# Low parts of the weights subtracted by GpSimd in place of VectorE in an eight-core stack of attention layers

## The chip, the cores and the metric

One Trainium2 chip, all 8 cores. Each core runs the same program on 4 of the 32 sequences; nothing is exchanged between cores. The metric is the device time of the slowest core in microseconds (us).

## What is computed

Four blocks, one behind the other, on x (32 sequences of 112 tokens, 256 features) with a context of 375 tokens: L0 is cross-attention with ternary weights; L1 is masked self-attention, masked cross-attention and a mixture of 8 experts; L2 is cross-attention and a feed-forward layer; L3 is causal self-attention, cross-attention and a feed-forward layer. Every attention has 16 heads of 16 features. Cut to what matters:

```
q, k, v = norm(x) @ wq + bq, src @ wk + bk, src @ wv + bv
a = softmax(q k^T / 4 + mask) v
x = x + a @ wo + bo
x = x + gelu(norm(x) @ w1 + b1) @ w2 + b2        # F2, F3
```

Products are made in split precision: an operand is rounded to the matmul type as a high part, and what is left (operand minus high part) is the low part. A product is then three matmuls, high x high, high x low and low x high. The low parts of the weights are what this case is about.

## The kernel before

**Stages.** `prepare` (0 to 27 us) loads and makes ternary weights. The first `layers` call (27 to 311 us) runs the group L0, L1S, L1C; `experts` (311 to 526 us) the mixture; the second `layers` call (526 us to the end) runs L2, F2, L3S, L3C, F3. Within a group the unit of work is one layer for one sequence. Units are numbered through: in the first group 0 to 3 are L0, 4 to 7 L1S, 8 to 11 L1C; in the second 0 to 3 are L2, 4 to 7 F2, 8 to 11 L3S, 12 to 15 L3C, 16 to 19 F3.

**Order.** Each engine runs a list written out by hand in `ORDERS`, one per group and engine. A word such as `K0.12` is stage K, part 0, unit 12. An engine does its words strictly in that order and waits at each for what it needs; so a late word holds up everything behind it on its engine. TensorE's list interleaves several units.

**The stages named later.** W: high part of a weight on ScalarE (L949, L926 for feed-forward) and low part on VectorE (L1046, L1025), four pieces per layer. For attention a piece is one 128x512 matrix in the order K, V, Q, O; for feed-forward it is half of w1 or w2, 128x1024. The first use of each piece on TensorE waits for its low part. CS on GpSimd: the context's high part (cast, L898) and low part (L900); the K and V products of a cross layer wait for it. STAT on GpSimd: bias row added to x (L906), or mask made additive (L912); STAT on VectorE: normalised x (L1057, L1054). XL, QL, OL on VectorE: low parts of x, q and the attention's output (L1152, L1146, L1158); QH: q's high part (L1143). S: scores on TensorE (L1305), their row maxima on VectorE (L1104, L1095, L1100), two PSUM banks, so each side waits for the other. NMD, NM, NMS: negated maxima (L1115), their transpose, their copy into the stacked q (L1120, L1013). T: scores transposed (L1331), exponentials on ScalarE (L1000). RS on VectorE: Newton steps for the next norm (L255, L258), instructions on one column.

**The SyncE queue.** SyncE issues all transfers of a group in one list. KD, QD write a unit's k and q to scratch (after KL, QL); KR, QR read them back stacked (kS, qS), after KD, QD landed; S of that unit waits for both. CL loads context. WL, WX load the next layer's weights into the one staging tile `attn_w` and wait until all low parts of the weights in it have been made:

```
elif st == "WL":
    if k:
        sp.wait_ge(*sg.after("fw_lo", un, 2))
    elif un.before(B).layer.ffn:
        sp.wait_ge(*sg.after("fw_lo", un.before(B)))
    else:
        sp.wait_ge(*sg.after("w_lo", un.before(B)))
```

Of the kernel before, what the change touches and what calls it, by code (L numbers as in the profile page):

```python
# [330 lines left out]
def prepare(nc, t, m, sg):  # L331
# [4 lines left out]
    with ExitStack() as st:  # L336
# [147 lines left out]
        "pool": """VC0.0 STAT0.0 STAT0.1 CS0.1 STAT0.2 STAT0.3 STAT0.4 STAT0.5 CS0.2 CS0.3 STAT0.6 STAT0.7 CS0.8 STAT0.8  # L484
            CS0.9 STAT0.9 CS0.10 STAT0.10 CS0.11 STAT0.11""",
# [18 lines left out]
            BN0.0 S11.1 S12.1 S13.1 S14.1 S15.1 NMD1.1 OL0.0 NMS1.1 OX0.0 KL0.3 RS0.0 S0.2 RS1.0 S1.2 KL1.3 W0.4  # L504
            RS2.0 S2.2 RS3.0 S3.2 RS4.0 S4.2 RS5.0 S5.2 RS6.0 S6.2 RS7.0 S7.2 RS8.0 NMD0.2 RS9.0 S8.2 NMS0.2 RS10.0
            S9.2 BR0.1 RS11.0 BN0.1 STAT0.4 S10.2 W1.4 W2.4 S11.2 S12.2 S13.2 OL0.1 S14.2 S15.2 S0.3 NMD1.2 S1.3
            XL0.4 S2.3 S3.3 S4.3 OX0.1 AMB0.4 RS0.1 QS0.4 NMS1.2 QH0.4 RS1.1 QL0.4 RS2.1 KL0.4 RS3.1 S5.3 RS4.1 S6.3
            RS5.1 S7.3 RS6.1 NMD0.3 RS7.1 S8.3 NMS0.3 RS8.1 S9.3 RS9.1 S10.3 RS10.1 S11.3 RS11.1 S12.3 STAT0.5 BR0.2
            S13.3 BN0.2 S14.3 S15.3 XL0.5 NMD1.3 S0.4 QS0.5 OL0.2 QH0.5 NMS1.3 QL0.5 S1.4 KL0.5 NMD0.4 S2.4 NMS0.4
            OX0.2 S3.4 RS0.2 NMD1.4 RS1.2 AMB0.5 RS2.2 AMB0.6 NMS1.4 RS3.2 RS4.2 RS5.2 BR0.3 RS6.2 BN0.3 RS7.2 MM0.6  # L510
            RS8.2 RS9.2 ANS0.6 RS10.2 ANM0.6 RS11.2 S0.5 STAT0.6 OL0.3 S1.5 BR0.4 NMD0.5 XL0.6 NMS0.5 W3.4 BN0.4 S2.5
            OX0.3 QS0.6 RS0.3 QH0.6 RS1.3 QL0.6 RS2.3 OL0.4 RS3.3 S3.5 KL0.6 NMD1.5 RS4.3 OX0.4 NMS1.5 RS5.3 AMB0.7
            RS6.3 RS7.3 RS8.3 MM0.7 RS9.3 RS10.3 ANS0.7 RS11.3 RS0.4 STAT0.7 RS1.4 ANM0.7 RS2.4 RS3.4 BR0.5 RS4.4
            BN0.5 RS5.4 XL0.7 RS6.4 RS7.4 RS8.4 RS9.4 RS10.4 OL0.5 RS11.4 QS0.7 STAT0.8 QH0.7 QL0.7 OX0.5 S0.6 S1.6
            KL0.7 NMD0.6 W0.8 NMS0.6 W1.8 W2.8 XL0.8 S2.6 S3.6 KL0.8 NMD1.6 KL1.8 NMS1.6 RS0.5 AMB0.8 MM0.8 RS1.5
            RS2.5 ANS0.8 RS3.5 S0.7 S1.7 QS0.8 NMD0.7 QH0.8 RS4.5 QL0.8 NMS0.7 RS5.5 S2.7 RS6.5 S3.7 RS7.5 NMD1.7
            RS8.5 BR0.6 RS9.5 BN0.6 RS10.5 ANM0.8 KL0.9 NMS1.7 RS11.5 KL1.9 STAT0.9 OL0.6 MM0.9 AMB0.9 OX0.6 ANS0.9
            RS0.6 XL0.9 RS1.6 ANM0.9 RS2.6 RS3.6 RS4.6 RS5.6 RS6.6 RS7.6 QS0.9 S0.8 QH0.9 S1.8 QL0.9 S2.8 S3.8 S4.8
            S5.8 S6.8 BR0.7 RS8.6 BN0.7 S7.8 KL0.10 NMD0.8 S8.8 KL1.10 OL0.7 NMS0.8 S9.8 S10.8 RS9.6 S11.8 S12.8
            RS10.6 S13.8 S14.8 S15.8 RS11.6 NMD1.8 STAT0.10 OX0.7 W3.8 NMS1.8 S0.9 S1.9 S2.9 XL0.10 S3.9 S4.9 S5.9  # L520
            MM0.10 S6.9 ANS0.10 S7.9 RS0.7 NMD0.9 RS1.7 AMB0.10 QS0.10 NMS0.9 QH0.10 S8.9 S9.9 QL0.10 RS2.7 ANM0.10
            S10.9 S11.9 S12.9 S13.9 S14.9 RS3.7 S15.9 RS4.7 NMD1.9 RS5.7 BR0.8 NMS1.9 KL0.11 RS6.7 BN0.8 KL1.11 RS7.7
            AMB0.11 RS8.7 RS9.7 RS10.7 RS11.7 OL0.8 STAT0.11 S0.10 S1.10 MM0.11 S2.10 XL0.11 ANS0.11 S3.10 S4.10
            OX0.8 QS0.11 S5.10 QH0.11 S6.10 QL0.11 S7.10 S8.10 NMD0.10 S9.10 NMS0.10 S10.10 S11.10 S12.10 BR0.9
            S13.10 S14.10 BN0.9 S15.10 RS0.8 NMD1.10 RS1.8 ANM0.11 OL0.9 NMS1.10 RS2.8 RS3.8 OX0.9 S0.11 S1.11 S2.11
            S3.11 S4.11 S5.11 S6.11 S7.11 S8.11 NMD0.11 RS4.8 S9.11 NMS0.11 S10.11 S11.11 S12.11 S13.11 BR0.10 S14.11
            BN0.10 S15.11 RS5.8 NMD1.11 RS6.8 RS7.8 NMS1.11 OL0.10 RS8.8 RS9.8 RS10.8 RS11.8 RS0.9 RS1.9 OX0.10 RS2.9
# [34 lines left out]
        "pool": """VC0.0 STAT0.0 STAT0.1 STAT0.2 CS0.1 STAT0.3 CS0.2 CS0.3 STAT0.4 STAT0.5 STAT0.6 STAT0.7 STAT0.8 STAT0.9  # L562
            STAT0.10 STAT0.11 CS0.12 STAT0.12 CS0.13 STAT0.13 CS0.14 STAT0.14 CS0.15 STAT0.15 STAT0.16 STAT0.17
            STAT0.18 STAT0.19""",
# [19 lines left out]
            QL0.0 STAT0.2 XL0.1 QS0.1 STAT0.3 XL0.2 W0.4 KL0.1 KL1.1 QH0.1 W1.4 QL0.1 CN0.3 CN1.3 CN2.3 QS0.2 XL0.3  # L584
            S0.0 S1.0 S2.0 S3.0 S4.0 S5.0 S6.0 QH0.2 QL0.2 KL0.2 S7.0 KL1.2 NMD0.0 S8.0 S9.0 S10.0 NMS0.0 S11.0 S12.0
            S13.0 S14.0 S15.0 QS0.3 NMD1.0 NMS1.0 W2.4 S0.1 S1.1 QH0.3 S2.1 QL0.3 W3.4 S3.1 S4.1 S5.1 S6.1 S7.1 S8.1
            NMD0.1 BR0.0 BN0.0 KL0.3 S9.1 KL1.3 S10.1 NMS0.1 S11.1 S12.1 S13.1 S14.1 S15.1 OL0.0 NMD1.1 OX0.0 NMS1.1
            RS0.0 W0.8 RS1.0 RS2.0 RS3.0 RS4.0 RS5.0 S0.2 S1.2 S2.2 S3.2 S4.2 S5.2 RS6.0 S6.2 S7.2 S8.2 NMD0.2 RS7.0
            S9.2 S10.2 S11.2 NMS0.2 S12.2 S13.2 S14.2 S15.2 BR0.1 NMD1.2 BN0.1 NMS1.2 RS8.0 W1.8 S0.3 S1.3 S2.3 RS9.0
            RS10.0 S3.3 S4.3 STAT0.4 S5.3 S6.3 S7.3 S8.3 NMD0.3 S9.3 S10.3 S11.3 NMS0.3 S12.3 XL0.4 S13.3 S14.3 OL0.1  # L590
            W2.8 S15.3 OX0.1 NMD1.3 RS0.1 NMS1.3 RS1.1 RS2.1 RS3.1 RS4.1 RS5.1 RS6.1 RS7.1 RS8.1 RS9.1 RS10.1 BR0.2
            STAT0.5 BN0.2 XL0.5 HB0.4 OL0.2 OX0.2 HB1.4 RS0.2 HL0.4 RS1.2 RS2.2 RS3.2 RS4.2 HL1.4 BR0.3 RS5.2 BN0.3
            RS6.2 HB0.5 RS7.2 HB1.5 RS8.2 RS9.2 OL0.3 RS10.2 STAT0.6 OX0.3 RS0.3 W3.8 RS1.3 RS2.3 RS3.3 XL0.6 RS4.3
            RS5.3 RS6.3 RS7.3 OX0.4 RS8.3 RS9.3 RS10.3 RS0.4 HL0.5 STAT0.7 HL1.5 RS1.4 RS2.4 RS3.4 RS4.4 RS5.4 RS6.4
            RS7.4 RS8.4 RS9.4 RS10.4 XL0.7 STAT0.8 OX0.5 HB0.6 HB1.6 RS0.5 RS1.5 HL0.6 RS2.5 RS3.5 HL1.6 RS4.5 RS5.5
            RS6.5 RS7.5 RS8.5 RS9.5 RS10.5 STAT0.9 XL0.8 OX0.6 RS0.6 RS1.6 RS2.6 RS3.6 RS4.6 RS5.6 RS6.6 RS7.6 KL0.8
            QS0.8 RS8.6 QH0.8 RS9.6 QL0.8 HB0.7 HB1.7 RS10.6 XL0.9 STAT0.10 HL0.7 HL1.7 QS0.9 KL0.9 QH0.9 QL0.9
            XL0.10 OX0.7 RS0.7 S0.8 RS1.7 S1.8 RS2.7 NMD0.8 RS3.7 RS4.7 RS5.7 RS6.7 KL0.10 RS7.7 S2.8 RS8.7 S3.8
            RS9.7 NMD1.8 RS10.7 NMS0.8 STAT0.11 NMS1.8 QS0.10 S0.9 QH0.10 S1.9 QL0.10 NMD0.9 S2.9 S3.9 NMS0.9 NMD1.9
            BR0.8 BN0.8 NMS1.9 XL0.11 OL0.8 W0.12 OX0.8 RS0.8 KL0.11 RS1.8 QS0.11 RS2.8 QH0.11 RS3.8 QL0.11 RS4.8  # L600
            S0.10 RS5.8 RS6.8 S1.10 RS7.8 NMD0.10 RS8.8 RS9.8 W1.12 RS10.8 BR0.9 STAT0.12 BN0.9 W2.12 S2.10 NMS0.10
            XL0.12 KL0.12 KL1.12 S3.10 NMD1.10 OL0.9 NMS1.10 QS0.12 S0.11 QH0.12 OX0.9 QL0.12 RS0.9 S1.11 RS1.9
            NMD0.11 RS2.9 S2.11 RS3.9 NMS0.11 RS4.9 S3.11 RS5.9 NMD1.11 RS6.9 RS7.9 RS8.9 RS9.9 RS10.9 STAT0.13
            NMS1.11 BR0.10 BN0.10 XL0.13 KL0.13 KL1.13 QS0.13 OL0.10 QH0.13 S0.12 QL0.13 S1.12 S2.12 OX0.10 S3.12
            RS0.10 RS1.10 RS2.10 RS3.10 RS4.10 S4.12 S5.12 S6.12 S7.12 S8.12 NMD0.12 S9.12 RS5.10 BR0.11 RS6.10
            BN0.11 KL0.14 RS7.10 S10.12 KL1.14 RS8.10 NMS0.12 RS9.10 S11.12 RS10.10 S12.12 STAT0.14 S13.12 S14.12
            S15.12 S0.13 NMD1.12 XL0.14 S1.13 NMS1.12 S2.13 S3.13 S4.13 OL0.11 QS0.14 S5.13 QH0.14 OX0.11 QL0.14
            S6.13 S7.13 RS0.11 NMD0.13 RS1.11 S8.13 RS2.11 S9.13 RS3.11 S10.13 RS4.11 NMS0.13 RS5.11 S11.13 RS6.11
            W3.12 RS7.11 S12.13 RS8.11 S13.13 RS9.11 S14.13 RS10.11 S15.13 STAT0.15 NMD1.13 BR0.12 BN0.12 KL0.15
            NMS1.13 KL1.15 S0.14 S1.14 XL0.15 S2.14 S3.14 QS0.15 QH0.15 S4.14 QL0.15 S5.14 S6.14 W0.16 S7.14 S8.14  # L610
            NMD0.14 OL0.12 S9.14 S10.14 S11.14 NMS0.14 S12.14 S13.14 OX0.12 W1.16 S14.14 S15.14 RS0.12 NMD1.14 BR0.13
# [1138 lines left out]
```

## Time and profile before

| | us |
|---|---|
| median of 3 runs | 870.32 |
| the runs | 869.48, 870.32, 878.96 |
| the profiled execution: its own time | 867.95 |
| its span on core 3, the slowest | 866.2 |
| spans of the 8 cores | 849.9 to 866.2 |
| TensorE busy (matmul) | 712.8 (82%) |
| VectorE busy | 541.9 (63%), 1571 instructions |
| ScalarE busy | 433.8 (50%) |
| GpSimd busy | 83.7 (10%), 82 instructions |

The profile is of one execution on its slowest core. In its rows PE is TensorE, PEld its weight loads, DVE VectorE, ACT ScalarE, POOL GpSimd, SPq the SyncE queue. A time in brackets behind an instruction is the idle time of its engine just before it and what ended that. The chain of waits is followed back from the last instruction to what released each step.

### The profile page before, as it was taken

The page shows a single profiled execution, that of the slowest core. Times are in us where ns is not written, and L with a number is a line of the kernel's source. Part 1 is how long each engine was busy: PE and PEld are TensorE (multiplying, and loading weights), DVE is VectorE, ACT ScalarE, POOL GpSimd, SP SyncE. Part 2 cuts the span into 40 slices and gives each one's busy share as a digit, 9 for nine tenths or more (in the row PEclk, how much of TensorE's full clock was granted, in tenths as well). Part 3 has the DMA queues.
Part 4 walks back from the last instruction along what each step waited for, and adds up shares of the span by engine and source line. Part 5 has one row for each costly group of instructions (what it writes and reads, how often), then busy time and mean ns, then how long its engine had stood idle before and what let it go on. Part 6 is the DMA issues. An engine that isn't in the chain of part 4 may idle for free. (4 is left out here: it accounts for less than half of the span.)

```text
span 866.2 us, 15895 instructions; the slowest of 8 cores (849.9 to 866.2 us)
## 1 busy us (share of the span) xinstructions
PE 712.8 (82%) x5746; PEld 622.2 (72%) x5746; DVE 541.9 (63%) x1571; ACT 433.8 (50%) x935; POOL 83.7 (10%) x82
## 2 busy tenths in 40 slices
...
GB/s 162 209 159 151 141 76 82 99 88 175 167 156 128 14 65 118 115 99 116 115 115 98 50 1 93 214 177 171 49 2 58 120 84 133 162 122 155 74 2 22
DMA packets 87149, 93.89 MB, mean 108 GB/s; under 512 B 56488, under 2 KB 81440, under 8 KB 83616
## 3 DMA queue, kind: packets, MB, share of 16 engines
...
## 5 line engine op out<-in xcount | busy, mean ns | idle before, releaser
L1305 PE MATMUL psum<-kS,qS 128*112 128x376 f32 (+1 forms) x384 | 125.7, 400 | 54.7 <-DMA qS<-q_scratch 32.4
L1305 PEld LDWEIGHTS psum<-kS,qS 128*112 128x112 f32 x384 | 68.7, 211 | 80.3 <-DMA qS<-q_scratch 34.5
L1331 PE MATMUL psum<-qS,kS 128*125 128x224 f32 (+1 forms) x448 | 96.1, 317 | 9.5 <-DVE qS L1120 3.8
L1331 PEld LDWEIGHTS psum<-qS,kS 128*125 128x125 f32 (+1 forms) x448 | 76.2, 203 | 26.2 <-DVE qS L1120 8.5
L1104 DVE TENSOR_REDUCE L2mx<-psum 112x1 f32<-112x375 f32 x128 | 66.2, 542 | 39.9 <-PE psum L1305 38.4
L181 PE MATMUL psum<-MOEw2H,MOEhH 128*112 128x256 f32 x288 | 81.2, 282 | 3.8 <-DVE x_all L1567 3.8
L181 PE MATMUL psum<-MOEw2L,MOEhH 128*112 128x256 f32 x288 | 80.9, 281 | 0.0
L181 PE MATMUL psum<-MOEw2H,MOEhL 128*112 128x256 f32 x288 | 80.8, 281 | 0.0
L1000 ACT ACTIVATE L2P<-psum 125x448 f32<-125x448 f32 (+1 forms) x112 | 57.0, 544 | 35.5 <-PE psum L1331 23.4
L1471 ACT ACTIVATE MOEhf<-psum 128x448 f32<-128x448 f32 x72 | 39.9, 554 | 68.9 <-PE psum L181 65.0
L1000 ACT ACTIVATE L0P<-psum 125x448 f32<-125x448 f32 (+1 forms) x112 | 57.0, 545 | 28.1 <-PE psum L1337 20.2
L1100 DVE CUSTOM_DVE_ANT_0 L0junk<-psum,L0mb 112x112 f32<-112x112 f32 (+1 forms) x128 | 47.2, 404 | 21.2 <-PE psum L1305 20.9
L1579 DVE TENSOR_TENSOR MOEhL<-MOEhf,MOEhH 128x448 fp32r<-128x448 f32 x72 | 44.2, 622 | 25.8 <-ACT MOEhH L1471 25.8
L181 PE MATMUL psum<-MOEhnH,MOEw1H 128*128 128x448 f32 x144 | 54.1, 375 | 4.6 <-DVE MOEhnL L1511 4.6
L181 PEld LDWEIGHTS psum<-MOEw2H,MOEhH 128*112 128x112 f32 x288 | 50.5, 175 | 4.8 <-DVE x_all L1567 4.7
L181 PE MATMUL psum<-MOEhnL,MOEw1H 128*128 128x448 f32 x144 | 53.7, 373 | 0.0
L181 PE MATMUL psum<-MOEhnH,MOEw1L 128*128 128x448 f32 x144 | 53.5, 372 | 0.0
L181 PEld LDWEIGHTS psum<-MOEw2L,MOEhH 128*112 128x112 f32 x288 | 50.5, 175 | 0.2
L181 PEld LDWEIGHTS psum<-MOEw2H,MOEhL 128*112 128x112 f32 x288 | 50.4, 175 | 0.0
L1104 DVE TENSOR_REDUCE L0mx<-psum 112x1 f32<-112x375 f32 x64 | 33.4, 542 | 26.4 <-PE psum L1305 25.6
L906 POOL TENSOR_TENSOR x_all<-x_all,row 112x256 f32<-112x256 f32 x24 | 25.4, 1057 | 178.9 <-DVE L2xn L1057 174.5
L1471 ACT ACTIVATE MOEhH<-psum 128x448 fp32r<-128x448 f32 x72 | 39.7, 551 | 0.0
...
## 6 DMA issues: line engine op xcount, KB each, us to landing
...
```

The lines of the kernel that those rows point to most:

```text
L181: ins = pe.matmul(out, lhsT[a], rhs[b], start=first and n == 0, stop=last and n == 2)
L906: pool.tensor_tensor(x[:, un.n, :], x[:, un.n, :], y.row(m, "b2" if y.ffn else "bo", S), ALU.add)\
L1000: act.activation(P[0:y.KS, i, kt, 4 * quad:4 * quad + 4, :], PS[0:y.KS, k % 2, 0:4 * S].rearrange("p (j s) -> p j s", j=4), ACT.Exp)\
L1100: ins = dve.tensor_tensor_reduce(out=junk[:, k % 2, j * y.KEYS:(j + 1) * y.KEYS], in0=sc, in1=mb[:, un.par, 0:y.KEYS], scale=1.0, scalar=- ...
L1104: ins = dve.reduce_max(mx[:, h:h + 1], sc, AX.X)
L1305: ins = pe.matmul(PS[0:S, 2 + k % 2, n * y.KP:(n + 1) * y.KP], qS[:, un.par, h // 2, h % 2, :], kS[:, un.par, h // 2, 0:y.KP], start=n == ...
L1331: ins = pe.matmul(PS[0:y.KS, k % 2, 2 * S * n:2 * S * (n + 1)], kS[:, un.par, j, kt * y.KS:(kt + 1) * y.KS], qS[:, un.par, j, :, :], start ...
L1471: ins = act.activation(dst, PS[:, k % 4, 0:TOK], ACT.Silu)
L1579: dve.tensor_tensor(hT[1][:, k, :], hf[:, k % 2, :], hT[0][:, k, :].bitcast(F32), ALU.subtract)\
```

## The change

All weight pieces from the second layer of each group on (units 4 and 8 in the first group; 4, 8, 12, 16 in the second) have their low part subtracted by GpSimd. Pieces of the groups' first layers stay on VectorE. The waits, tiles and semaphores are the same; ScalarE's, TensorE's and SyncE's lists are unchanged. VectorE's lists lose these words and are otherwise the same. GpSimd's lists gain them:

```diff
-        "pool": """VC0.0 STAT0.0 STAT0.1 CS0.1 STAT0.2 STAT0.3 STAT0.4 STAT0.5 CS0.2 CS0.3 STAT0.6 STAT0.7 CS0.8 STAT0.8
-            CS0.9 STAT0.9 CS0.10 STAT0.10 CS0.11 STAT0.11""",
+        "pool": """VC0.0 STAT0.0 STAT0.1 CS0.1 STAT0.2 STAT0.3 STAT0.4 STAT0.5 CS0.2 CS0.3 W0.4 W1.4 W2.4 STAT0.6 W3.4
+            STAT0.7 CS0.8 W0.8 W1.8 W2.8 STAT0.8 CS0.9 STAT0.9 CS0.10 W3.8 STAT0.10 CS0.11 STAT0.11""",
...
-        "pool": """VC0.0 STAT0.0 STAT0.1 STAT0.2 CS0.1 STAT0.3 CS0.2 CS0.3 STAT0.4 STAT0.5 STAT0.6 STAT0.7 STAT0.8 STAT0.9
-            STAT0.10 STAT0.11 CS0.12 STAT0.12 CS0.13 STAT0.13 CS0.14 STAT0.14 CS0.15 STAT0.15 STAT0.16 STAT0.17
-            STAT0.18 STAT0.19""",
+        "pool": """VC0.0 STAT0.0 STAT0.1 STAT0.2 CS0.1 STAT0.3 CS0.2 W0.4 W1.4 W2.4 W3.4 CS0.3 STAT0.4 W0.8 W1.8 W2.8
+            STAT0.5 STAT0.6 W3.8 STAT0.7 STAT0.8 STAT0.9 STAT0.10 STAT0.11 W0.12 W1.12 W2.12 CS0.12 STAT0.12 CS0.13
+            STAT0.13 CS0.14 W3.12 STAT0.14 CS0.15 STAT0.15 W0.16 W1.16 W2.16 W3.16 STAT0.16 STAT0.17 STAT0.18
+            STAT0.19""",
...
+                elif st == "W" and y.ffn:
+                    pool.wait_ge(*sg.after("fw_hi", un, k + 1))
+                    staged, hi, lo = wide_weight(("w1", "w2")[k // 2], k % 2)
+                    pool.tensor_tensor(lo, staged, hi.bitcast(F32), ALU.subtract).then_inc(sg["fw_lo"], 1)
+                elif st == "W":
+                    pool.wait_ge(*sg.after("w_hi", un, k + 1))
+                    i = W_ORDER[k]
+                    pool.tensor_tensor(wl[:, i, :, :], m["w"][:, i, :, :], wh[:, i, :, :].bitcast(F32), ALU.subtract)\
+                        .then_inc(sg["w_lo"], 1)
```

## Rows read from the trace of the kernel before

**Rows 1.** The chain that ended last, its shares by engine:

```profile
PE 21%; DMA 6%; SPq 4%; DVE 3%; ACT 3%; issue 2%; ACTq 0%; DVEq 0%
```

**Rows 2.** Waits of TensorE: us in total, times, longest:

```profile
PE psum L1305 <- DMA qS<-q_scratch: 32.4, 9, 10.7
...
PE psum L1305 <- DVE L2mx L1104: 4.3, 15, 0.5
```

**Rows 3.** Busy time by engine in one stretch, core 3:

```profile
714.00:801.00 87.00, 71.38 (x643) 60.77 (x642) 61.27 (x159) 46.75 (x109) 13.23 (x12) 0.88 0.71 143
```

**Rows 4.** Groups by shape on VectorE: busy us, mean ns, idle before:

```profile
L1046 DVE TENSOR_TENSOR L0wl<-attn_w,L0wh 128x512 fp32r<-128x512 f32 x12 | 8.8, 758 | 0.0
L1046 DVE TENSOR_TENSOR L2wl<-attn_w,L2wh 128x512 fp32r<-128x512 f32 x12 | 8.1, 684 | 2.2 <-ACT L2wh L949 2.2
...
L258 DVE SCALAR_TENSOR_TENSOR root<-root 112x1 f32<-112x1 f32 x56 | 10.1, 180 | 1.1
...
L1025 DVE TENSOR_TENSOR L2w1L<-attn_w,L2w1H 128x1024 fp32r<-128x1024 f32 x4 | 4.9, 1217 | 0.8 <-ACT L2w1H L926 0.7
L1025 DVE TENSOR_TENSOR L2w2L<-attn_w,L2w2H 128x1024 fp32r<-128x1024 f32 x4 | 4.9, 1214 | 1.0 <-ACT L2w2H L926 1.0
```

**Rows 5.** GpSimd in order of time: start, length in us, line, tiles:

```profile
23.47 1.73 POOL L364 TENSOR_TENSOR attn_w<-attn_w,tern 128x512 f32<-128x512 f32 x1 [3.70 <-DVE tern L360]
...
554.06 1.65 POOL L900 TENSOR_TENSOR cL<-w2f,cH 128x750 fp32r<-128x750 f32 x1
...
632.19 0.73 POOL L906 TENSOR_TENSOR x_all<-x_all,row 112x256 f32<-112x256 f32 x1 [11.95 <-DVE L2xn L1057]
```

**Rows 6.** In order of time, 713 to 718 us, several engines:

```profile
713.35 1.15 ACT L949 ACTIVATE L2wh<-attn_w 128x512 fp32r<-128x512 f32 x2 [2.25 <-PE psum L181]
713.42 0.81 POOL L898 CAST cH<-ctx 128x750 fp32r<-128x750 f32 x1 [25.59 <-PE psum L181]
...
714.31 1.97 POOL L900 TENSOR_TENSOR cL<-ctx,cH 128x750 fp32r<-128x750 f32 x1
...
714.69 1.60 DVE L258 SCALAR_TENSOR_TENSOR rs<-root 112x1 f32<-112x1 f32 x1
...
716.38 0.36 DVE L1057 TENSOR_SCALAR L2xn<-x_all,mv,rs 112x256 f32<-112x256 f32 x1
...
717.11 0.66 PE L181 MATMUL psum<-cH,L2wh 128*128 128x376 f32 x1
```

**Rows 7.** In order of time, 578 to 600 us, four engines:

```profile
578.01 1.06 ACT L926 ACTIVATE L2w2H<-attn_w 128x1024 fp32r<-128x1024 f32 x1
...
580.82 0.38 DVE L1146 TENSOR_TENSOR L2qHL<-L2qf,L2qHL 128x224 fp32r<-128x224 f32 x1
...
581.56 2.49 SPq L859 DMA_DIRECT2D q_scratch<-L2qHL  x4
...
587.51 0.46 SPq L871 DMA_DIRECT2D kS<-k_scratch  x1
...
599.12 0.40 PE L1305 MATMUL psum<-kS,qS 128*112 128x376 f32 x1 [3.17 <-issue]
```

**Rows 8.** In order of time, 619 to 623 us, three engines:

```profile
619.51 0.73 POOL L906 TENSOR_TENSOR x_all<-x_all,row 112x256 f32<-112x256 f32 x1 [34.38 <-DVE L2xn L1057]
...
621.77 0.22 DVE L1115 TENSOR_SCALAR nmx<-L2mx,L2amb 112x16 f32<-112x16 f32 x1
...
622.51 0.43 PE L1305 MATMUL psum<-kS,qS 128*112 128x376 f32 x1 [0.18 <-DVE L2mx L1104]
```

**Rows 9.** In order of time, first group, VectorE and the score matmuls:

```profile
118.35 0.40 PE L1305 MATMUL psum<-kS,qS 128*112 128x376 f32 x1 [2.99 <-issue]
...
191.61 2.22 DVE L1046 TENSOR_TENSOR L0wl<-attn_w,L0wh 128x512 fp32r<-128x512 f32 x2
...
201.41 0.97 PE L1305 MATMUL psum<-kS,qS 128*112 128x112 f32 x4 [1.44 <-issue]
```

**Rows 10.** In order of time, 558 to 574 us, SyncE queue and ScalarE:

```profile
558.18 0.45 SPq L842 DMA_DIRECT2D attn_w<-ffn_w_dram  x1
561.65 0.33 SPq L869 DMA_DIRECT2D kS<-k_scratch  x1
...
573.60 1.06 ACT L926 ACTIVATE L2w2H<-attn_w 128x1024 fp32r<-128x1024 f32 x1
```

More of the change, by code:

```diff
@@ L503 @@
             NMD1.0 NMS1.0 S0.1 S1.1 QH0.3 S2.1 S3.1 S4.1 S5.1 S6.1 S7.1 QL0.3 NMD0.1 S8.1 S9.1 NMS0.1 S10.1 BR0.0
[L504 to L527, printed above, removed]
@@ new lines @@
+            BR0.1 RS11.0 BN0.1 STAT0.4 S10.2 S11.2 S12.2 S13.2 OL0.1 S14.2 S15.2 S0.3 NMD1.2 S1.3 XL0.4 S2.3 S3.3
+            S4.3 OX0.1 AMB0.4 RS0.1 QS0.4 NMS1.2 QH0.4 RS1.1 QL0.4 RS2.1 KL0.4 RS3.1 S5.3 RS4.1 S6.3 RS5.1 S7.3 RS6.1
+            NMD0.3 RS7.1 S8.3 NMS0.3 RS8.1 S9.3 RS9.1 S10.3 RS10.1 S11.3 RS11.1 S12.3 STAT0.5 BR0.2 S13.3 BN0.2 S14.3
+            S15.3 XL0.5 NMD1.3 S0.4 QS0.5 OL0.2 QH0.5 NMS1.3 QL0.5 S1.4 KL0.5 NMD0.4 S2.4 NMS0.4 OX0.2 S3.4 RS0.2
+            NMD1.4 RS1.2 AMB0.5 RS2.2 AMB0.6 NMS1.4 RS3.2 RS4.2 RS5.2 BR0.3 RS6.2 BN0.3 RS7.2 MM0.6 RS8.2 RS9.2
@@ new lines @@
+            ANS0.6 RS10.2 ANM0.6 RS11.2 S0.5 STAT0.6 OL0.3 S1.5 BR0.4 NMD0.5 XL0.6 NMS0.5 BN0.4 S2.5 OX0.3 QS0.6
+            RS0.3 QH0.6 RS1.3 QL0.6 RS2.3 OL0.4 RS3.3 S3.5 KL0.6 NMD1.5 RS4.3 OX0.4 NMS1.5 RS5.3 AMB0.7 RS6.3 RS7.3
+            RS8.3 MM0.7 RS9.3 RS10.3 ANS0.7 RS11.3 RS0.4 STAT0.7 RS1.4 ANM0.7 RS2.4 RS3.4 BR0.5 RS4.4 BN0.5 RS5.4
+            XL0.7 RS6.4 RS7.4 RS8.4 RS9.4 RS10.4 OL0.5 RS11.4 QS0.7 STAT0.8 QH0.7 QL0.7 OX0.5 S0.6 S1.6 KL0.7 NMD0.6
+            NMS0.6 XL0.8 S2.6 S3.6 KL0.8 NMD1.6 KL1.8 NMS1.6 RS0.5 AMB0.8 MM0.8 RS1.5 RS2.5 ANS0.8 RS3.5 S0.7 S1.7
@@ new lines @@
+            QS0.8 NMD0.7 QH0.8 RS4.5 QL0.8 NMS0.7 RS5.5 S2.7 RS6.5 S3.7 RS7.5 NMD1.7 RS8.5 BR0.6 RS9.5 BN0.6 RS10.5
+            ANM0.8 KL0.9 NMS1.7 RS11.5 KL1.9 STAT0.9 OL0.6 MM0.9 AMB0.9 OX0.6 ANS0.9 RS0.6 XL0.9 RS1.6 ANM0.9 RS2.6
+            RS3.6 RS4.6 RS5.6 RS6.6 RS7.6 QS0.9 S0.8 QH0.9 S1.8 QL0.9 S2.8 S3.8 S4.8 S5.8 S6.8 BR0.7 RS8.6 BN0.7 S7.8
+            KL0.10 NMD0.8 S8.8 KL1.10 OL0.7 NMS0.8 S9.8 S10.8 RS9.6 S11.8 S12.8 RS10.6 S13.8 S14.8 S15.8 RS11.6
+            NMD1.8 STAT0.10 OX0.7 NMS1.8 S0.9 S1.9 S2.9 XL0.10 S3.9 S4.9 S5.9 MM0.10 S6.9 ANS0.10 S7.9 RS0.7 NMD0.9
```

92 lines of the change are left out of this document (48 added, 44 removed).

## The prediction

> **What bounds the kernel now.** I read the chain that ended last first [rows 1]. TensorE is its largest part, and the next largest item is not an engine but transfers: the q and k rows that go out to scratch and come back. VectorE is 3% of the chain although it is busy for 63% of the span. So taking work off VectorE pays only where VectorE, at that moment, holds up TensorE or a transfer. The waits of TensorE say the same [rows 2]: score matmuls waited 32.4 us in 9 places for the stacked q, and 4.3 us in 15 small places for VectorE's maxima in the second group. The stage 714 to 801 us [rows 3] shows TensorE busy 71 of 87 us, VectorE 61, GpSimd 13: there is room on GpSimd on average, and the question is whether there is room at the moments that matter.
>
> **What is removed.** VectorE loses 24 subtractions: 8 of each of the two L1046 groups (4 of the 12 in each belong to the first layer and stay) and all 8 of L1025 [rows 4]. At their undisturbed 0.68 and 1.22 us that is 16 x 0.68 + 8 x 1.22 = 20.6 us. This is the ceiling of any gain.
>
> **What is added.** GpSimd gets the same 24. The trace of before has no such instruction there, so I bound it. GpSimd's adds of 256 columns take 0.73 us and its subtractions of 750 columns 1.65 us [rows 5], a slope of 0.92/494 = 1.86 ns a column. That gives 0.73 + 256 x 0.00186 = 1.21 us for 512 columns and 2.16 us for 1024. The other end is the 512-column addition that ran beside VectorE: 1.73 us [rows 5]. I take 1.21 and 2.16, since those rows are the same operation left alone: 16 x 1.21 + 8 x 2.16 = 36.6 us on GpSimd.
>
> **The two engines get in each other's way.** While GpSimd's cL subtraction ran from 714.31 to 716.28, a VectorE instruction on one column took 1.60 us, to 716.29, where its kind takes 0.18 in the mean [rows 4, 6]. It did not slow down in proportion; it ended when GpSimd did. At 191.61 two VectorE subtractions took 2.22 us where two take 1.36 [rows 4, 9]. So a VectorE instruction with two SBUF inputs (low parts L1146, L1152, L1158, Newton steps L255, L258), or a wide SBUF-to-SBUF one (L1057, L1143, and L1115), waits for the end of GpSimd's, and the reverse. Instructions that read PSUM, the maxima above all, go on.
>
> The Trainium skill ("SBUF — State Buffer", Who interferes with whom) states this as a rule: a shared port pair, held for the whole instruction by whichever engine came first. By that rule, the trace agrees (1.60 beside 0.18). The rule speaks against the change, and its full weight is the second rival below.
>
> **Place by place**, with every subtraction put where GpSimd's new order and ScalarE's high part allow it.
>
> First group (layers 1S and 1C, 8 subtractions): nothing. The subtractions at 111 us are off VectorE, but the next unit's scores wait 2.99 us at 118.35 for transfers sent before them. Those at 191 us are followed by a wait of 1.44 us at 201.41 for transfers likewise already under way [rows 9]. The gain goes into these waits. So does a small loss: W0.8 now runs behind CS0.8 on GpSimd, where it ran beside it, so K0.8 starts up to one subtraction (1.21 us) later, and the scores wait anyway.
>
> (a) K0.12, the largest term. ScalarE makes the second and third high parts of layer 3C from 713.35 on, two in 1.15 us [rows 6]. GpSimd's new order has W1.12 and W2.12 ahead of CS0.12; in the kernel before, CS0.12 began at 713.42 and its low part ended at 716.28. Now: high part there at 713.9, W1.12 to 715.2, W2.12 to 716.5, or 716.8 with the normalisation L1057 (0.36 us) slipping in between. Then the cast (0.81) to 717.7 and the subtraction (1.65) to 719.4, with 0.1 us between instructions. K0.12 needs cL. It began at 717.11 [rows 6]; now about 719.6: **+2.5 us**, with everything on TensorE's hand-written order behind it, the transfers of units 12 and 13 included. Nothing hides it.
>
> (b) QL0.3. W3.4 (1024 columns) can start on GpSimd when its high part is done, 578.01 + 1.06 = 579.1, and ends at 581.3 [rows 7]. QH0.3 and QL0.3 on VectorE need the pair in just this stretch. QL0.3 ran from 580.82 to 581.20; with QH0.3 let in at 581.3 and a maximum between, it ends at about 582.4. The SyncE queue took it up at 581.56, so QD0.3 leaves 0.9 us later. Behind it in that queue are WL0.8 (1 MB) and KR0.2, whose last part was issued at 587.51 and was what TensorE waited 3.17 us for, until 599.12 [rows 7]. **+0.9 us**. VectorE gets back 1.22 us there, but the next maxima had to wait for TensorE anyway.
>
> (c) NMD0.3. STAT0.4 frees GpSimd at 620.24, and then three subtractions stand one behind the other, at 620.3, 621.5 and 622.7. L1115 at 621.77 (0.22 us, SBUF only) meets the second: it waits until 622.7. Behind it are maxima that TensorE was already waiting for at 622.51 [rows 8]. **+0.9 us**.
>
> (d) The feed-forward weights of unit 4. W0.4 and W1.4 now stand behind CS0.2, which ends at 554.06 + 1.65 = 555.7 [rows 5]: they run to 560.1. WL1.4 left at 558.18 because the SyncE queue got there then; now it leaves at about 560.3, and KR0.1 behind it had its own wait to 561.65 [rows 10], so nothing else in the queue moves. XL0.3 may be held for part of W0.4, ahead of the first maximum. The load is 2.1 us later; ScalarE uses it at 573.60 [rows 10], 15.4 us after the issue before and 13.3 after it now. I take 0, and 0 to 1.5 us for the range.
>
> (e) The rest (W3.8, W.8 and W.12 singly, W.16): the loads behind them (WX0.8, WL0.12, WL0.16, WL1.16) leave at about the same time or earlier, since GpSimd is idle when the high part comes and VectorE was not. Taking four pieces of 1.22 us off VectorE in the last layer may give a little back, and one more held L1115 may cost as much. I take 0, and -1.5 to +1 for the range.
>
> **Sum**: 2.5 + 0.9 + 0.9 = +4.3 us on an execution whose own time is 867.95 us, so 872.3. That execution lies 2.4 us under the median of the runs shown and its lower two average 869.9, so in the terms of the runs: 869.9 + 4.3 = 874.2, rounded to **874.0 us**. The likeliest case has a range of its own, 870 to 879.
>
> **Rivals.**
> 1. *Faster: VectorE paces TensorE.* For it: VectorE is busy 61 of 87 us in 714 to 801 [rows 3], and TensorE's small waits for maxima [rows 2]. Against it: the 3% of the chain and the transfer waits that swallow what is gained. If half of the 20.6 us were on the path and none of the losses came: 869.9 - 10.3 = 859.6; all of it: 849.3. It is faster by over 1% from 8.7 us of net gain. Chance 0.14.
> 2. *Slower: the pair.* One mechanism, everywhere: VectorE stands still for the whole 36.6 us in which GpSimd subtracts, saves its 20.6, and both are on the path: +16.0, 885.9. For it: the 1.60 us row, and instructions that need the pair are everywhere on VectorE (56 of one Newton form alone [rows 4]). Against it: maxima and evictions from PSUM go on, and 13 us of GpSimd work in 714 to 801 did not stop TensorE. It decides by over 1% from 8.7 us, about half of that. Chance 0.18.
> 3. *Nothing: both effects stay off the path,* because CS0.12's delay is taken up by the waits for transfers behind it [rows 2], as in the first group. 870. Chance 0.16.
> The forecast itself: 0.52.
>
> The Trainium skill ("GPSIMD Engine Reference", Elementwise — side-by-side cycle accounting) gives 4497 ns for a two-input operation of 2048 fp32 columns. As an estimate from that page, 1024 columns would be 2.2 us and the GpSimd total about 36 us, so the sum would come out the same. No run here shows 2048 columns on GpSimd.
>
> **How the numbers follow.** About 1% (8.7 us) is what a measurement of this kernel can tell from no change. Faster by over 1%: most of rival 1, 0.10. Slower by over 1% (above 879): most of rival 2 and the top of the forecast, 0.13 + 0.05 = 0.18. Between: 0.72. The range 863 to 882 takes in the gains of (e) and of half of rival 1, and the stretched GpSimd price (1.73 for 1.21, that is 24 times up to 0.5 to 0.9 us of which a third on the path).
>
> **What would show it.** Step by step: 16 instructions of 128x512 and 8 of 128x1024 on GpSimd at 1.2 and 2.2 us or more; VectorE busy some 10 to 20 us less, since part of the saving returns as long Newton steps and low parts; in the last layer's first K matmuls a wait for cL of about 2.5 us where there was none; QD0.3's issue 0.9 us later and the wait near 599 with it; TensorE's waits for maxima near 622 longer. The forecast is wrong if K0.12's wait does not appear, if VectorE's held instructions are on the path in more than the three places named, or if waits for transfers shrink, which would mean that VectorE was the one who started them.

## The result and the profile after

| | before | changed |
|---|---|---|
| median of the runs, us | 869.9 (4 runs) | 876.86 (4 runs) |
| ratio, 95% interval | | 1.0088 [1.0045, 1.0130] |
| the same in a second set of runs on one chip | 868.95 (29 runs) | 876.45 (13 runs), 1.0096 [1.0063, 1.0128] |
| the profiled execution, span on core 3 | 867.95, 866.2 | 875.83, 874.0 |
| VectorE busy, instructions | 541.9, 1571 | 526.8, 1547 |
| GpSimd busy, instructions | 83.7, 82 | 120.0, 106 |

The changed kernel is slower by 0.9 to 1.0%, about 8 us. The intervals keep that apart from zero, and both reach over 1%. The measured 876.86 lies inside the forecast's range of 863 to 882, but the forecast was +4.1 us (874.0), about half of the measured loss. Some executions were slower as a whole, mostly with the cores of one die at a lower granted clock: the ratios and intervals here and below leave them out, the medians do not, and the comparison of stretches further down leaves out the two profiles (again, W3.8 back) that were taken of such executions.

Lines of the new code lie 5 further down (L1305 is now L1310). The page of the changed kernel, busy times and the chain that ended last:

```profile
PE 720.8 (82%) x5746; PEld 632.1 (72%) x5746; DVE 526.8 (60%) x1547; ACT 433.7 (50%) x935; POOL 120.0 (14%) x106
...
PE 21%; DMA 4%; DVE 3%; SPq 3%; issue 2%; ACT 2%; DVEq 0%; ACTq 0%
```

Against [rows 1] the chain looks the same. VectorE is 15.1 us less busy, where 20.6 us of subtractions left it; so by this estimate 5.5 us came back in instructions that it still has. The groups on GpSimd (busy us, mean ns, idle before), changed kernel:

```profile
L899 POOL TENSOR_TENSOR L0wl<-attn_w,L0wh 128x512 fp32r<-128x512 f32 x8 | 10.2, 1291 | 36.3 <-ACT L0wh L958 36.3
L899 POOL TENSOR_TENSOR L2wl<-attn_w,L2wh 128x512 fp32r<-128x512 f32 x8 | 10.1, 1277 | 44.1 <-ACT L2wh L958 44.1
L895 POOL TENSOR_TENSOR L2w1L<-attn_w,L2w1H 128x1024 fp32r<-128x1024 f32 x4 | 9.6, 2402 | 14.8 <-ACT L2w1H L935 14.8
L895 POOL TENSOR_TENSOR L2w2L<-attn_w,L2w2H 128x1024 fp32r<-128x1024 f32 x4 | 9.5, 2375 | 34.1 <-ACT L2w2H L935 34.1
```

1.28 and 2.39 us for 1.21 and 2.16, 39.4 us in all for 36.6. TensorE's waits in the changed kernel (us in total, times, longest):

```profile
PE psum L1310 <- DMA qS<-q_scratch: 30.0, 7, 9.3
PE psum L1310 <- issue: 17.0, 7, 4.0
...
PE psum L1310 <- DVE L2mx L1109: 4.7, 14, 1.1
...
PE psum L181 <- issue: 2.0, 1, 2.0
```

Against [rows 2] the last line is new: one wait of 2.0 us of a matmul that reads cH. It is K0.12. The second line was this in the kernel before:

```profile
PE psum L1305 <- issue: 14.4, 6, 3.2
```

The two lines of waits ahead of score matmuls make 47.0 us together, for 46.8 before. The prediction named shrinking transfer waits as a sign of being wrong; that sign is not there. The stretch that answers to [rows 3], 91 us for 87, same columns:

```profile
718.00:809.00 91.00, 77.03 (x639) 66.02 (x638) 57.38 (x153) 45.93 (x108) 20.98 (x17) 0.82 0.66 136
```

TensorE is busy 77.0 us for 71.4 with nearly the same number of matmuls, and its granted clock is 0.82 for 0.88. So in this stretch of this execution part of the loss is not waiting, but a slower TensorE.

Now the places, in order of time, core 3 of the changed kernel. K0.12, which answers to [rows 6]:

```profile
716.91 1.15 ACT L958 ACTIVATE L2wh<-attn_w 128x512 fp32r<-128x512 f32 x2 [2.25 <-PE psum L181]
717.62 2.49 POOL L899 TENSOR_TENSOR L2wl<-attn_w,L2wh 128x512 fp32r<-128x512 f32 x2 [9.73 <-ACT L2wh L958]
718.91 1.36 DVE L1062 TENSOR_SCALAR L2xn<-x_all,mv,rs 112x256 f32<-112x256 f32 x1
720.06 0.87 POOL L907 CAST cH<-ctx 128x750 fp32r<-128x750 f32 x1
721.01 1.66 POOL L909 TENSOR_TENSOR cL<-ctx,cH 128x750 fp32r<-128x750 f32 x1
722.77 0.58 PE L181 MATMUL psum<-cH,L2wh 128*128 128x376 f32 x1 [2.04 <-issue]
```

The two weight pieces run ahead of the context, cL is there at 722.67 and TensorE begins at 722.77. The normalisation on VectorE took 1.36 us for 0.36: it ended at 720.27, 0.16 us after the pieces and when GpSimd had gone on to the cast. XL0.3 and the feed-forward pieces of unit 4, with [rows 10] for the load:

```profile
559.75 4.82 POOL L895 TENSOR_TENSOR L2w1L<-attn_w,L2w1H 128x1024 fp32r<-128x1024 f32 x2
561.08 1.27 DVE L1157 TENSOR_TENSOR L2xL<-L2xT,L2xH 128x224 fp32r<-128x224 f32 x1 [1.33 <-ACT L2xH L966]
562.28 0.99 DVE L1109 TENSOR_REDUCE L2mx<-psum 112x1 f32<-112x375 f32 x2
562.87 1.11 PE L1310 MATMUL psum<-kS,qS 128*112 128x376 f32 x2 [1.10 <-DVE L2mx L1109]
564.59 0.34 SPq L842 DMA_DIRECT2D attn_w<-ffn_w_dram  x1
```

The low part of x stood still until the first piece ended (559.75 + 2.41 = 562.16), the first maxima behind it came late, and the scores waited 1.10 us where they had waited 0.47. QH0.3, QL0.3 and KR0.2, which answer to [rows 7]:

```profile
583.10 2.40 POOL L895 TENSOR_TENSOR L2w2L<-attn_w,L2w2H 128x1024 fp32r<-128x1024 f32 x1 [2.06 <-ACT L2w2H L935]
583.98 1.65 DVE L1148 CAST L2qHL<-L2qf 128x224 fp32r<-128x224 f32 x1
...
586.01 0.38 DVE L1151 TENSOR_TENSOR L2qHL<-L2qf,L2qHL 128x224 fp32r<-128x224 f32 x1
586.41 2.50 SPq L859 DMA_DIRECT2D q_scratch<-L2qHL  x4
...
603.70 0.62 PE L1310 MATMUL psum<-kS,qS 128*112 128x376 f32 x1 [3.69 <-issue]
```

And NMD0.3, which answers to [rows 8]:

```profile
625.40 3.86 POOL L899 TENSOR_TENSOR L2wl<-attn_w,L2wh 128x512 fp32r<-128x512 f32 x3
...
627.31 0.64 DVE L1120 TENSOR_SCALAR nmx<-L2mx,L2amb 112x16 f32<-112x16 f32 x1
627.87 1.60 DVE L1109 TENSOR_REDUCE L2mx<-psum 112x1 f32<-112x375 f32 x3
628.45 0.42 PE L1310 MATMUL psum<-kS,qS 128*112 128x376 f32 x1 [0.59 <-DVE L2mx L1109]
```

L1120 ends at 627.95, where the second of the three pieces ends (625.40 + two thirds of 3.86 = 627.97).

### The profile page after: what moved, and what is told of

The parts are those of the page before. It is cut to its first block and busy times, and to the rows that moved or that the text cites. A ratio compares the mean times of both kernels' runs of the same rounds, so it can differ in the third digit from the quotient of the medians.

```text
span 874.0 us, 15895 instructions; the slowest of 8 cores (857.6 to 874.0 us)
## 1 busy us (share of the span) xinstructions
PE 720.8 (82%) x5746; PEld 632.1 (72%) x5746; DVE 526.8 (60%) x1547; ACT 433.7 (50%) x935; POOL 120.0 (14%) x106
## 5 line engine op out<-in xcount | busy, mean ns | idle before, releaser
L1310 PE MATMUL psum<-kS,qS 128*112 128x376 f32 (+1 forms) x384 | 129.7, 412 | 56.4 <-DMA qS<-q_scratch 30.0
L1310 PEld LDWEIGHTS psum<-kS,qS 128*112 128x112 f32 x384 | 71.4, 219 | 82.0 <-DMA qS<-q_scratch 32.5
L1336 PE MATMUL psum<-qS,kS 128*125 128x224 f32 (+1 forms) x448 | 99.4, 326 | 9.6 <-DVE qS L1125 4.9
L1336 PEld LDWEIGHTS psum<-qS,kS 128*125 128x125 f32 (+1 forms) x448 | 80.4, 213 | 26.1 <-DVE qS L1125 8.2
L1009 ACT ACTIVATE L2P<-psum 125x448 f32<-125x448 f32 (+1 forms) x112 | 57.4, 544 | 41.2 <-PE psum L1336 28.6
L915 POOL TENSOR_TENSOR x_all<-x_all,row 112x256 f32<-112x256 f32 x24 | 23.6, 981 | 127.3 <-DVE L2xn L1062 122.3
```

Source lines behind the costliest of these rows:

```text
L915: pool.tensor_tensor(x[:, un.n, :], x[:, un.n, :], y.row(m, "b2" if y.ffn else "bo", S), ALU.add)\
L1009: act.activation(P[0:y.KS, i, kt, 4 * quad:4 * quad + 4, :], PS[0:y.KS, k % 2, 0:4 * S].rearrange("p (j s) -> p j s", j=4), ACT.Exp)\
L1310: ins = pe.matmul(PS[0:S, 2 + k % 2, n * y.KP:(n + 1) * y.KP], qS[:, un.par, h // 2, h % 2, :], kS[:, un.par, h // 2, 0:y.KP], start=n == ...
L1336: ins = pe.matmul(PS[0:y.KS, k % 2, 2 * S * n:2 * S * (n + 1)], kS[:, un.par, j, kt * y.KS:(kt + 1) * y.KS], qS[:, un.par, j, :, :], start ...
```

## The experiments

The kernels ran in three sets, each on one chip with its own runs of the kernel before. Ratios are to the kernel before. An order is given for GpSimd's list unless said otherwise; a piece that leaves it stands on VectorE at its old place. Where a layer's pieces are split over the two engines, a piece also waits for the one before it on the other engine; this is in all runs but the first.

**The changed kernel again.** No edit.

> The changed kernel once more, unaltered, to size the change and to stand beside the next three on one chip. Theory A (three or four places where a word on GpSimd or VectorE stands behind a weight subtraction): slower than the kernel before by 4 to 8 us, with a wait of about 2 us or more of the first K matmuls of layer 3C for cL, the wait near 599 about 0.8 us longer and the one near 622.5 about 0.8 us longer than before. Theory B (the difference of 7 us between the medians is mostly the chip's own scatter and granted clock, since the experts' stage, where no instruction differs, also came out later): 0 to 3 us slower.

1.0096 [1.0063, 1.0128], that is 5.5 to 11.1 us. This is theory A's size; theory B, at most 3 us and mostly scatter, falls.

**CS0.12 first.**

```diff
-            ... STAT0.11 W0.12 W1.12 W2.12 CS0.12 STAT0.12 CS0.13
+            ... STAT0.11 W0.12 CS0.12 W1.12 W2.12 STAT0.12 CS0.13
```

> On GpSimd the context split CS0.12 goes ahead of W1.12 and W2.12; nothing else changes. Theory A: the wait of about 2 us at K0.12 goes (to under 0.3), and of it 1 to 2.5 us stays to the end, so 1 to 2.5 us less than the changed kernel. Rival: the wait goes, and the wait for the stacked q of the next cross unit, near 743 in the kernel before, grows by the same 2 to 3 us, so nothing is gained. Rival by the pair alone: the position on GpSimd does not matter, since VectorE is held for the same time, and the time stays.

1.0065 [1.0027, 1.0103], about 2.7 us less than the changed kernel beside it (the intervals overlap, so the total alone does not show it). The place itself is clear; GpSimd and TensorE, core 3 of this kernel:

```profile
707.89 0.81 POOL L911 CAST cH<-ctx 128x750 fp32r<-128x750 f32 x1 [9.18 <-PE psum L181]
708.78 1.66 POOL L913 TENSOR_TENSOR cL<-ctx,cH 128x750 fp32r<-128x750 f32 x1
710.38 2.60 POOL L904 TENSOR_TENSOR L2wl<-attn_w,L2wh 128x512 fp32r<-128x512 f32 x2
...
710.83 0.42 PE L181 MATMUL psum<-cH,L2wh 128*128 128x376 f32 x1
```

No wait at K0.12. The order on GpSimd decides, not that the subtractions run there. The stretch from 713 to 722 us of the kernel before is 6.9 us, for 11.2 in the changed one, and the wait near 743, which the recorded rival had growing by 2 to 3 us, is 3.8 us over the cores for 3.3.

**W0.8 and W1.8 early.**

```diff
-            ... CS0.3 STAT0.4 W0.8 W1.8 W2.8
+            ... CS0.3 W0.8 W1.8 STAT0.4 W2.8
```

> On GpSimd W0.8 and W1.8 go ahead of STAT0.4, which waits 34 us there for its input, so that only W2.8 stands behind it. Theory A (NMD0.3 on VectorE is held by a GpSimd subtraction): the wait of the score matmul near 622.5 of the kernel before, 0.16 there and 0.96 in the changed one over the cores, goes back to under 0.3, and 0.5 to 1 us is gained behind it. Rival: the wait has to do with something else than GpSimd's three subtractions in a row and stays at about 0.9.

1.0081 [1.0049, 1.0113]. The wait near 622.5 is 0.18 us over the cores, from 0.96. NMD0.3 and the matmul behind it, core 3 of this kernel:

```profile
617.87 0.23 DVE L1130 TENSOR_SCALAR nmx<-L2mx,L2amb 112x16 f32<-112x16 f32 x1
...
618.61 0.43 PE L1320 MATMUL psum<-kS,qS 128*112 128x376 f32 x1 [0.18 <-DVE L2mx L1119]
```

So the three subtractions in a row were the cause. The gain in the total, some 1.3 us by the stretch, is below what the timing tells.

**W3.4 back on VectorE.**

```diff
-            ... CS0.2 W0.4 W1.4 W2.4 W3.4 CS0.3
+            ... CS0.2 W0.4 W1.4 W2.4 CS0.3
```

> The last feed-forward piece of unit 4, W3.4 (128x1024), goes back to VectorE, at the place it had in the kernel before. Theory A (it holds QH0.3 and QL0.3, so the transfers behind them leave later): the wait near 599 goes from 3.7 back to 2.9 us, and about 0.8 us is gained; VectorE pays 1.2 us for it near 581, of which up to 0.9 us may be on the path, since the changed kernel made up 0.9 us between 578 and 583. Rival (only the relief of VectorE counts): the time is 0.9 us longer than the changed kernel's.

1.0110 [1.0058, 1.0161]: no gain in the total. The wait near 599 fell to 1.73 us over the cores, below the 2.92 of the kernel before, and the stretch 580 to 599 to 18.0 us from 19.8; this execution had lost 2.4 us more in the first group than the mean of the kernels with the same order there. The wait went the way that theory A says, but to 1.2 us less than it says; why, is taken up under (b) below. The total says nothing.

**The first group alone.**

```diff
-        "pool": """... CS0.2 W0.4 W1.4 W2.4 W3.4 CS0.3 ...   (second group)
+        "pool": """... CS0.2 CS0.3 ...   (second group as before)
```

> Only the eight subtractions of the first group move to GpSimd; the second group is as in the kernel before. By the prediction's step for the first group: no difference, within 1 us. Theory C, formed since: with W3.8 done at once on an idle GpSimd the next weight load leaves about 1 us earlier against the transfers around it, and TensorE's wait for the stacked q near 243.5 grows from 3.6 to 4.5 us (so it was over the cores in the changed kernel): slower by 1 to 2 us.

0.9970 [0.9929, 1.0011]: no loss to be seen, as the prediction had it, and against theory C. Its profile, like those of all kernels with these pieces moved, says otherwise (below).

**W3.8 of the first group back on VectorE.**

```diff
-            ... CS0.9 STAT0.9 CS0.10 W3.8 STAT0.10 ...
+            ... CS0.9 STAT0.9 CS0.10 STAT0.10 ...
```

> The changed kernel with one piece of the first group, W3.8 (128x512), back on VectorE at its old place, so that the 1 MB weight load behind it leaves no earlier than before. Theory C: the wait near 243.5 goes back from 4.5 to about 3.6 us over the cores, and the time is about 1 us less than the changed kernel's. Rival (K0.8, which starts later behind CS0.8, is what makes that q late, or it is scatter): the wait stays at 4.5.

1.0113 [1.0069, 1.0156], no gain. The wait near 243.5 was 4.03 us, between the two values expected, so it settles nothing: the two other profiles of that chip with the first group's pieces moved have 4.06 and 4.01, and single cores lie between 1.6 and 6.1 in this one. What sets this wait stays open.

**Four columns for each piece.** The low parts are left out but for four columns; the feed-forward ones are zero, the attention ones those of an earlier layer.

```diff
-                    pool.tensor_tensor(lo, staged, hi.bitcast(F32), ALU.subtract).then_inc(sg[lo_sem], 1)
+                    pool.tensor_tensor(lo[:, 0, 0:4], staged[:, 0, 0:4], hi[:, 0, 0:4].bitcast(F32), ALU.subtract)\
+                        .then_inc(sg[lo_sem], 1)
```

> The changed kernel with GpSimd's 24 subtractions cut to 4 columns each, in the same places of its list: the low parts of those weights are otherwise stale or zero, and VectorE makes none of them (two zeroings of low tiles stand on GpSimd ahead of CS0.2 in time that it waits anyway). It shows what VectorE's relief is worth alone. Theory A (few places, GpSimd's duration in them): the waits near 622.5 and at K0.12 go to 0.2 or less, and the time falls to that of the kernel before less 1 to 3 us. Rival 1 (VectorE paces TensorE): 8 to 20 us less than before. If the loss came from the granted clock or from scatter and not from GpSimd's work, it stays 4 us or more above before.

0.9992 [0.9963, 1.0021]. No loss is left to see, and nothing is gained: 20.6 us of work taken off VectorE, with nothing put in its place, bring at most 0.37%, 3.2 us, by the interval. Rival 1 falls here. At K0.12, core 3 of this kernel:

```profile
709.25 0.20 POOL L904 TENSOR_TENSOR L2wl<-attn_w,L2wh 128x4 fp32r<-128x4 f32 x1 [5.89 <-ACT L2wh L966]
709.77 0.24 POOL L904 TENSOR_TENSOR L2wl<-attn_w,L2wh 128x4 fp32r<-128x4 f32 x1 [0.32 <-ACT L2wh L966]
709.96 0.80 POOL L915 CAST cH<-ctx 128x750 fp32r<-128x750 f32 x1
...
712.60 0.41 PE L181 MATMUL psum<-cH,L2wh 128*128 128x376 f32 x1 [2.17 <-issue]
```

The expectation of 0.2 us or less at K0.12 missed: TensorE still waited 2.17 us there. What is left of the delay is not GpSimd's working time. The pieces stand ahead of the context in its list and wait for their high parts (the two waits for ACT in these lines), and the cast waits behind them. But the stretch 713 to 722 is 8.45 us, for 8.2 before, since the wait ahead of it for the normalised x (1.79 us over the cores) is 0: two waits side by side, of which only the longer counts.

**All places mended.** First group as before.

```diff
-            ... STAT0.3 CS0.2 W0.4 W1.4 W2.4 W3.4 CS0.3 STAT0.4 W0.8 W1.8 W2.8
+            ... STAT0.3 W0.4 W1.4 CS0.2 W2.4 CS0.3 W0.8 W1.8 STAT0.4 W2.8
...
-            ... W0.12 W1.12 W2.12 CS0.12 ...
+            ... W0.12 CS0.12 W1.12 W2.12 ...
```

> First group as in the kernel before. Second group: on GpSimd W0.4 and W1.4 ahead of CS0.2, W0.8 and W1.8 ahead of STAT0.4, CS0.12 ahead of W1.12 and W2.12; W3.4 on VectorE. Theory A with all its places mended: 7 to 10 us less than the changed kernel, so between 2 us less and 1 us more than the kernel before. Rival (the pair is paid everywhere, wherever the subtraction stands): the loss stays at 4 us or more over the kernel before.

1.0011 [0.9978, 1.0044]. 15 of the 16 subtractions of the second group still run on GpSimd, and no loss is left to see (0.44% at most, by the interval), where the second group alone in its first order lost 0.61% (below, on another chip; the intervals overlap). With the stretches below, which are back at their old length where the order was mended, this says that the loss was mostly one of places, not of the pair everywhere.

**The second group alone.** Pool list of the first group as before.

```diff
-            ... CS0.3 W0.4 W1.4 W2.4 STAT0.6 W3.4   (first group)
+            ... CS0.3 STAT0.6
```

> Only the sixteen subtractions of the second group move. If the loss sits wholly there, as the prediction has it: slower than the kernel before by 7 to 8 us, like the changed kernel. If the first group has a part in it (about 1.7 us by the lengths of its stretches 202 to 244 and 244 to 284 in the profiles): 5 to 6.5 us.

1.0061 [1.0022, 1.0100], 5.3 us: the second of the two expectations, though the interval holds both.

**The last layer's pieces back on VectorE.**

```diff
-            ... STAT0.15 W0.16 W1.16 W2.16 W3.16 STAT0.16 ...
+            ... STAT0.15 STAT0.16 ...
```

> The changed kernel with the last layer's four pieces (W.16, 128x1024 each) back on VectorE. The profiles of all kernels with them on GpSimd show the stretch from 819 us of the kernel before to the end 0.7 to 1.5 us longer than the kernel before, with the same waits within 0.1 us and a granted clock of 0.97 to 0.98 in place of 1.00. If it is their doing: that stretch is back at 41.0 us, and the time 1 us less than the changed kernel's. If it is the clock's own history of the stages ahead: no change.

1.0048 [1.0014, 1.0082]; the stretch from 819 to the end 41.66 us. The expected 41.0 was missed, but the kernel with the second group alone, on the same chip, has 43.07 there. Whether the total fell by the expected 1 us can't be told.

**Only W1.12 and W2.12 moved.**

```diff
-            STAT0.10 STAT0.11 CS0.12 STAT0.12 ...
+            STAT0.10 STAT0.11 CS0.12 W1.12 W2.12 STAT0.12 ...
```

> The kernel before with only W1.12 and W2.12 moved to GpSimd, behind CS0.12. From the runs with CS0.12 first: TensorE's wait for the normalised x near 716.8 goes from 1.8 to 0.5 or 0.9 us, the stretch 713 to 722 from 8.2 to 6.9, so 1.3 us less there; with the transfer wait near 743 behind it, up to 1 us of that is swallowed. So 0 to 1.3 us less than the kernel before. By rival 1 (VectorE paces): the same. By the pair: 0 to 1 us more.

1.0007 [0.9962, 1.0052]. The stretch 713 to 722 is 6.84 us, 1.2 to 1.4 less, as expected; the scores near 760 then waited 1.77 us over the cores for their stacked q, where they had waited 0.36. The 1.2 to 1.4 us gained at one point are not in the total, and a wait for a transfer two units on was 1.4 us longer. That the one made the other is likely, not shown.

**Mended, second form.** As mended, with W0.4, W1.4 behind CS0.2 and the last layer on VectorE.

```diff
-            ... STAT0.3 W0.4 W1.4 CS0.2 W2.4 CS0.3 ... W0.16 W1.16 W2.16 W3.16 STAT0.16
+            ... STAT0.3 CS0.2 W0.4 W1.4 W2.4 CS0.3 ... STAT0.16
```

> As the mended kernel, but with the feed-forward pieces of unit 4 in the changed kernel's order behind CS0.2 (W3.4 on VectorE) and the last layer's four on VectorE. The run with W3.4 back had the stretch 580 to 599 at 18.0 us, 1.4 less than the kernel before. If that belongs to this order: 1 to 3 us less than the kernel before. If it was one execution's luck: equal to the kernel before within 1 us.

1.0015 [0.9982, 1.0048]. The stretch 580 to 599 is 18.2 us, near the 18.0 with W3.4 back, so this order does shorten it; the total does not show it. No version beats the kernel before.

## Where the time went

One profile has scatter of some us in a core's total, but the same stretch of TensorE's list can be compared over 8 cores and many kernels. Each entry is the time between the same two matmuls (named by their time in [rows 1 to 10]'s kernel, core 3), mean over the cores, then over the kernels in which that stretch has the changed or the old order. "Again" and "W3.8 back" are left out.

| stretch | changed order | old order | difference | of it TensorE busy |
|---|---|---|---|---|
| 28 to 201 | 170.5 (7 kernels) | 169.3 (5) | +1.2 | +0.5 |
| 202 to 311 | 113.3 (7) | 111.6 (5) | +1.7 | +0.6 |
| 558 to 560, XL0.3 | 3.66 (6) | 2.98 (3) | +0.7 | 0.0 |
| 580 to 599, QL0.3 and KR0.2 | 19.8 (5) | 19.5 (3) | +0.3 | -0.2 |
| 622 to 630, NMD0.3 | 9.44 (5) | 8.10 (3) | +1.3 | +0.5 |
| 630 to 713 | 79.2 (6) | 78.7 (3) | +0.5 | 0.0 |
| 713 to 722, K0.12 | 11.23 (5) | 8.05 (2) | +3.2 | +1.2 |
| 722 to 743, scores of the next cross unit | 19.5 (5) | 20.7 (2) | -1.2 | -0.1 |
| 760 to 783 | 23.8 (5) | 22.9 (2) | +0.9 | +0.9 |
| 819 to the end | 42.3 (6) | 41.2 (5) | +1.1 | +1.0 |

The other stretches of the two groups differ by 0.4 us or less. All fifteen together make +9.5 us, against some 8 us timed; 3.9 of it is TensorE busy longer with the same matmuls. The kernels of the two orders do not overlap in 202 to 311 (112.6 to 114.2 against 111.0 to 112.1), 558 to 560 (3.38 to 3.83 against 2.84 to 3.09), 622 to 630 (8.31 to 10.47 against 8.09 to 8.10), 713 to 722 (11.13 to 11.37 against 7.89 to 8.22), 722 to 743, and the last stretch (41.75 to 43.07 against 40.84 to 41.66). They do in the other four, whose differences are not shown to be more than scatter.

The entries mix chips, and chips differ: from 311 to 528 us, where no instruction differs, TensorE was busy 198 us in the first two profiles and the first set, and 202 to 205 us in the other two sets (granted clock 0.96 and 0.90 to 0.92). So the sign was looked at within each set too. It holds in 202 to 311 and in the last stretch in both later sets, and in 558 to 560 and 622 to 630 in the last, the only set with both orders there. From 28 to 201 us it does not hold in the last set (168.8 us in the changed order, 168.6 to 169.8 in the old).

## Why the prediction was right, and where it was not

**The prices and the pair: right, a little low.** 1.28 and 2.39 us for 1.21 and 2.16. The held instructions are there as foreseen: L1062 1.36 us for 0.36, the cast of q 1.65 us for 0.27, L1120 0.64 for 0.22, each ending within 0.2 us of GpSimd's. The Trainium skill ("SBUF — State Buffer", Who interferes with whom) has whoever issues first hold the shared pair for the whole instruction; these rows of the trace agree. As a loss everywhere (rival 2) it fell: its price was 16 us, the whole loss is 8, and with 15 subtractions still on GpSimd in the second group the mended kernel is at 1.0011 [0.9978, 1.0044].

**First group, forecast nothing: open.** The timed comparison of that kernel alone agrees (0.9970 [0.9929, 1.0011]). The stretches do not: +2.9 us in seven profiles against five, 1.7 of it in the part that separates. The two readings can't both be whole. If the stretches are right, it isn't GpSimd's working time: the kernel with four columns for each piece is one of the seven, with 171.7 and 112.6 us. The swallowing itself was seen: near 113 TensorE's 0.4 us wait for a maximum went to 0, and the transfer wait at 118.35 grew from 3.3 to 4.0 over the kernels. What the step did not have is a longer wait for the stacked q at 243.5, 4.5 us over the kernels for 3.6.

**(a) K0.12, forecast +2.5 and "nothing hides it": the delay near, the rest not.** Counted from the same TensorE matmul (713.05 in the rows) and over the cores, the context's cast began 3.1 us later, as forecast, cL was there 2.8 us later and K0.12 began 2.1 us later. With four-column pieces the cast still began 1.35 us later, so of the 3.1 us 1.35 are waiting for the high parts ahead of it and some 1.8 the two subtractions. The stretch is +3.2 us: the wait is 2.9 us over the cores, 1.1 us of VectorE's relief is taken off it at the matmul before (1.79 to 0.69), and TensorE was busy 1.2 us longer behind it, at a granted clock of 0.83 for 0.90. Then 1.2 us came back near 743, where the scores had waited for transfers all along. Net +2.0. The step that failed is that everything behind it, transfers included, would be late by as much.

**(b) QL0.3, forecast +0.9: the mechanism right, the size not.** Cast and low part are held to the end of W3.4 and QD0.3 leaves at 586.41. The wait near 599 grew from 2.92 to 3.67 us, but the stretch by 0.3 only. The forecast was read off core 3, and there it is right: from the matmul at 579.89 to QD0.3's issue it was 1.67 us, and is now 2.58. But core 3 was the earliest. Over the cores QL0.3 ended 1.1 us later (1.44 and 2.54 us behind that matmul), and QD0.3 left only 0.4 later (2.21 and 2.57), since before the change the SyncE queue had come to it only 0.3 to 1.3 us after QL0.3's end. In the two kernels with W3.4 on VectorE and W0.4 to W2.4 on GpSimd behind CS0.2, it left 1.5 and 1.4 us behind the matmul; these have the short stretches of 18.0 and 18.2 us.

**(c) NMD0.3, forecast +0.9: right, and 0.4 too low.** The wait went from 0.16 to 0.96 us over the cores; the rest is again TensorE busy longer, clock 0.94 for 1.00. With W0.8 and W1.8 early both are gone.

**(d) Forecast 0: wrong.** The load did leave late and cost nothing that was seen. But XL0.3, named and put at nothing, was held 0.9 us with the first maxima behind it: +0.7. This is a fourth place beside the three named, which the prediction itself gave as a sign of being wrong.

**(e) Forecast 0: wrong at the end.** The last layer's four pieces cost 1.1 us. Waits grew by 0.1 us only; the rest is TensorE's busy time, and why it grew is not shown. The +0.9 at 760 to 783 is seen too in kernels without the changed order there (24.7 in the one with only W1.12 and W2.12 moved), so it isn't put down to any step.

**What the sum lacked as a whole** is a term for TensorE's clock, beside XL0.3, the last layer and whatever the first group costs. Every place was priced by its wait alone; where a wait was new, the matmuls behind it ran in part at the lower level, 1.2 GHz. In 713 to 722 this was 1.2 us on a wait of 3, in 622 to 630 0.5 on 0.8. There the clock went with the wait: without it the granted clock was 1.00 in 622 to 630, and in 713 to 722 0.94, 0.96 and 0.97 in the two mended kernels and the one with two pieces moved (0.88 with CS0.12 first alone). For the first group and the last layer it is only a guess.

**Rival 3**, both effects off the path, is wrong by the interval, and right of K0.12 for somewhat over a third of it (1.2 of 3.2 us).
